# Attention maxima subtracted by rows of the stacked operands instead of by four products a unit

## What was changed

`maxima` writes its results eight columns further, so that the turned maxima come out on rows 8 to 15 of a 16-row block. `copy_maxima` no longer copies 8x128 values to `mT`: one `scalar_tensor_tensor` takes the minimum of the turned maxima with a per-row bound and multiplies by a table `takes` that is nonzero only where row, unit, head of the pair and half agree, and writes 16 rows of 8 blocks of 128 straight into rows 96 to 111 of the stacked queries. The stacked keys hold the constant `MAX_OFF` in rows 104 to 111, so the two score products of `scores_turned` subtract the maxima themselves. (In layer 1, rows 96 to 103 are rewritten with the constant of the key mask by the same instruction.) The four products a unit with `pick` are gone, the products of `scores_turned` contract 112 rows and those of `scores` 104 instead of 128, and the wait for the maxima stands behind the mask product.

```diff
--- before.py
+++ after.py
@@ -47,6 +47,9 @@
 KEY_OFF = 2.0 ** 15
 OFF_EXPERT = 2.0 ** 15
 ROWS_Q, ROWS_LO, ROWS_K, ROWS_AUG = 0, 32, 64, 96
+
+SCORE_ROWS, STACK_ROWS = ROWS_AUG + 8, ROWS_AUG + 16
+MAX_OFF = 61440.0
 
 
 class Signal:
@@ -177,8 +180,11 @@
         rstd = sb("rstd", [P, 4, SEQS], F32)
         shift = sb("shift", [P, 4, SEQS], F32)
         ptmp = [sb(f"ptmp{f}", [P, 3, SEQS], F32) for f in range(4)]
-        negmax = sb("negmax", [P, 2, 8], BF16)
-        mT = sb("mT", [P, 2, P], BF16)
+        negmax = sb("negmax", [P, 2, 16], BF16)
+
+
+        takes = sb("takes", [P, 2, 2, KT], F32)
+        at_most = sb("at_most", [P, 1], F32)
         rden = [sb(f"rden{l}", [P, HEADS], F32) for l in range(2)]
         att = sb("att", [P, 2, D], F32)
         lg = sb("lg", [P, SEQS, E], F32)
@@ -226,7 +232,6 @@
         id32 = sb("id32", [P, P], F32)
         id16 = sb("id16", [P, P], F16)
         idb = sb("idb", [P, P], BF16)
-        pick = sb("pick", [P, 8, P], BF16)
         expert_of = sb("expert_of", [P, E, 64], F16)
         iota8 = sb("iota8", [P, E], F32)
         iota8i = sb("iota8i", [P, E], I32)
@@ -267,7 +272,7 @@
             return ps[:, b, :].rearrange("p (t e q) -> p t e q", t=KT, e=2)
 
         O = ps[:, OB, 0:HEADS * VW].rearrange("p (h w) -> p h w", h=HEADS)
-        maxT = ps[0:8, OB, 320:384].bitcast(BF16)
+        maxT = ps[0:16, OB, 320:384].bitcast(BF16)
         rankp = ps[:, F[1], 0:(SEQS + 1) * E].rearrange("p (s e) -> p s e", e=E)
         countp = ps[:, F[1], 64:64 + SEQS]
 
@@ -531,7 +536,7 @@
                     sp.wait_ge(summed.sem, summed.at(i - 1, 1))
                     sp.dma_start(base_rows[i - 1], x_out[:, :, :]).then_inc(base_stored.sem, 16)
 
-            sp.wait_ge(stacks_cleared, 3)
+            sp.wait_ge(stacks_cleared, 6)
             turns(run_turn, sp.Fori)
             for part in range(2):
                 sp.dma_start(EW[part], experts_w[part]).then_inc(experts_loaded, 16)
@@ -562,12 +567,11 @@
         @block.gpsimd
         def _(pool):
             pool.memset(b2f[:, :], 0.0).then_inc(consts_made, 1)
-            zeroed = [(id32, 0.0), (id16, 0.0), (idb, 0.0), (pick, 0.0), (expert_of, 0.0), (before16, 1.0)]
+            zeroed = [(id32, 0.0), (id16, 0.0), (idb, 0.0), (takes, 0.0), (at_most, MAX_OFF * 60000.0), (negmax, 0.0), (expert_of, 0.0), (before16, 1.0)]
             for t, v in zeroed:
                 pool.memset(t[tuple(slice(None) for _ in t.shape)], v).then_inc(const_step, 1)
             for t, v in ((c_eps, LN_EPS), (c_1eps, 1.0 + LN_EPS), (c_eps2, LN_EPS * LN_EPS), (c_mhalf, -0.5), (c_zero, 0.0), (ones_q, S_X), (ones_kv, S_W)):
                 pool.memset(t[:, :], v).then_inc(consts_made, 1)
-            pool.memset(mT[:, :, :], 0.0).then_inc(consts_made, 1)
             pool.memset(zeros[:, :], 0.0).then_inc(consts_made, 1)
             pool.memset(ones16[:, :], 1.0).then_inc(consts_made, 1)
             for e in range(E):
@@ -583,8 +587,12 @@
             for t in (id32, id16, idb):
                 pool.affine_select(out=t[:, :], in_=t[:, :], compare_op=ALU.not_equal, fill=1.0, base=0,
                                    pattern=[[-1, P]], channel_multiplier=1).then_inc(consts_made, 1)
-            pool.affine_select(out=pick[:, :, :], in_=pick[:, :, :], compare_op=ALU.not_equal, fill=1.0, base=0,
-                               pattern=[[-1, 8], [0, P]], channel_multiplier=1).then_inc(consts_made, 1)
+            pool.affine_select(out=takes[:, :, :, :], in_=takes[:, :, :, :], compare_op=ALU.not_equal,
+                               fill=1 / MAX_OFF, base=-8, pattern=[[-4, 2], [-1, 2], [-2, KT]],
+                               channel_multiplier=1).then_inc(const_step, 1)
+            pool.wait_ge(const_step, len(zeroed) + 1)
+            pool.memset(takes[0:8, :, :, :], -KEY_OFF / 2.0 ** 34).then_inc(consts_made, 1)
+            pool.memset(at_most[0:8, :], -2.0 ** 34).then_inc(consts_made, 1)
             pool.affine_select(out=expert_of[:, :, :], in_=expert_of[:, :, :], compare_op=ALU.not_equal,
                                fill=OFF_EXPERT, base=-16, pattern=[[-1, E], [0, 64]],
                                channel_multiplier=1).then_inc(consts_made, 1)
@@ -603,6 +611,11 @@
                 pool.memset(KF[l][:, :], 0.0).then_inc(stacks_cleared, 1)
             pool.wait_ge(stacks_zeroed, 2)
             pool.wait_ge(stacks_cleared, 2)
+            for l in range(2):
+                pool.memset(KF[l][ROWS_AUG:P, :], MAX_OFF).then_inc(stacks_cleared, 1)
+            pool.wait_ge(stacks_cleared, 4)
+            pool.memset(KF[0][ROWS_AUG:ROWS_AUG + 8, :], 0.0).then_inc(stacks_cleared, 1)
+            pool.wait_ge(stacks_cleared, 5)
             pool.memset(QF[1][ROWS_AUG:ROWS_AUG + 8, :], KEY_OFF).then_inc(stacks_cleared, 1)
 
             chains = {f: Chain(pool, s_, n_) for f, s_, n_ in
@@ -777,7 +790,8 @@
                               skip_group_check=True)
                 for t in range(KT):
                     for e in range(2):
-                        mm = pe.matmul(by_heads(SQ)[:, t, e, :], QS[l][:, j, e, t, tok], KS[l][:, j, t, tok],
+                        mm = pe.matmul(by_heads(SQ)[:, t, e, :], QS[l][0:SCORE_ROWS, j, e, t, tok],
+                                       KS[l][0:SCORE_ROWS, j, t, tok],
                                        start=(l == 1 and t == 0 and e == 0), stop=True, skip_group_check=True)
                 mm.then_inc(s_ready[l].by(u), 1)
 
@@ -795,7 +809,6 @@
                 tok = slice(s * P, (s + 1) * P)
                 bank = ST[v % 2]
                 k = v // 2
-                pe.wait_ge(mt_ready[l].sem, mt_ready[l].at(g, k))
                 if two_before:
                     l_, g_, v_ = two_before
                     pe.wait_ge(exp_done[l_].sem, exp_done[l_].at(g_, (v_, 1)))
@@ -803,12 +816,12 @@
                     pe.matmul(ps[:, bank, :].rearrange("p (n q) -> p n q", n=4), maskb[:, s, :],
                               idb[:, :].unsqueeze(1).to_broadcast([P, 4, P]), start=True, stop=False,
                               skip_group_check=True)
-                for c in range(4):
-                    pe.matmul(by_heads(bank)[:, c // 2, c % 2, :], pick[:, 4 * (v % 2) + c, :], mT[:, k % 2, :],
-                              start=(l == 1 and c == 0), stop=False, skip_group_check=True)
+
+                pe.wait_ge(mt_ready[l].sem, mt_ready[l].at(g, k))
                 for t in range(KT):
-                    mm = pe.matmul(by_heads(bank)[:, t, :, :], KS[l][:, j, t, tok], QS[l][:, j, :, t, tok],
-                                   start=False, stop=True, skip_group_check=True)
+                    mm = pe.matmul(by_heads(bank)[:, t, :, :], KS[l][0:STACK_ROWS, j, t, tok],
+                                   QS[l][0:STACK_ROWS, j, :, t, tok],
+                                   start=(l == 1 and t == 0), stop=True, skip_group_check=True)
                 mm.then_inc(st_ready[l].by(v), 1)
 
             def values(l, g, v, seq_before, maxima_turned):
@@ -1406,12 +1419,17 @@
             def maxima(l, g, u):
                 k, r = divmod(u, 2)
                 dve.wait_ge(s_ready[l].sem, s_ready[l].at(g, u))
-                dve.tensor_reduce(negmax[:, k % 2, 4 * r:4 * r + 4], ps[:, SQ, :].rearrange("p (c k) -> p c k", c=4),
+                dve.tensor_reduce(negmax[:, k % 2, 8 + 4 * r:12 + 4 * r], ps[:, SQ, :].rearrange("p (c k) -> p c k", c=4),
                                   AX, ALU.max, negate=True).then_inc(max_done[l].by(u), 1)
 
             def copy_maxima(l, g, k):
                 dve.wait_ge(t_ready[l].sem, t_ready[l].at(g, k))
-                dve.tensor_copy(mT[0:8, k % 2, :], maxT).then_inc(mt_ready[l].by(k), 1)
+                s, j = divmod(2 * k, 4)
+                rows = QF[l][ROWS_AUG:STACK_ROWS, :].rearrange("p (b n) -> p b n", n=TOK)[:, 4 * j:4 * j + 8, s * P:(s + 1) * P]
+                dve.scalar_tensor_tensor(out=rows, in0=maxT.unsqueeze(1).to_broadcast([16, 8, P]), scalar=at_most[0:16, :],
+                                         in1=takes[0:16, :, :, :].rearrange("p j e t -> p (j e t)").unsqueeze(2)
+                                         .to_broadcast([16, 8, P]), op0=ALU.min, op1=ALU.mult)\
+                    .then_inc(mt_ready[l].by(k), 1)
 
             def add_ffn0(g, m):
                 dve.wait_ge(e_sums.sem, e_sums.at(g, m))
```

## What the kernel has to compute

```python
def attention(q, k, v, mask):                    # 128 sequences, 16 heads, 128 x 128 scores
    scores = einsum("bhqd,bhkd->bhqk", q, k) / sqrt(16)
    scores = where(mask_allows, scores, -1e9)    # layer 0; -inf in layer 1
    probs = softmax(scores, axis=-1)
    return einsum("bhqk,bhkd->bhqd", probs, v)

x = x + tanh(g_xattn[0]) * attention(layernorm(x), ctx, ctx, mask0)
x = x + tanh(g_ffn[0]) * top1_experts(layernorm(x))
x = x + tanh(g_xattn[1]) * attention(layernorm(x) @ q_w.T + q_b, ctx @ k_w.T + k_b, ctx @ v_w.T + v_b, mask1)
x = x + tanh(g_ffn[1]) * (shared(layernorm(x)) + top2_experts(layernorm(x)))
```

## Where the time went without the edit

| | |
|---|---|
| time, median of 3 | 4422.78 us (4422.36 to 4424.69) |
| the profiled execution | 4424.34 us, span 4422.6 us |
| TensorE busy / weight loads | 3498.2 us (79%) / 2573.5 us (58%) |
| VectorE busy | 2871.9 us (65%) |
| ScalarE busy | 2399.8 us (54%) |
| GpSimd busy | 2656.4 us (60%) |
| four products with `pick` (L807), busy | 413.6 us in 4096 products |
| copy of the maxima (L1414) | 512 copies of 201 to 214 ns |

### One profiled run, no edit

How to read it: one execution, slowest core, us unless ns; L and a number is a source line. 1 busy time by engine, 2 the same in 40 slices (tenths; PEclk the granted TensorE clock), 3 DMA queues, 4 the chain that set the end, 5 groups by cost and what they waited for, 6 DMA issues and landing times. The chain is left out here.

```text
span 4422.6 us, 116490 instructions
## 1 busy us (share of the span) xinstructions
PE 3498.2 (79%) x40080; PEld 2573.5 (58%) x40081; DVE 2871.9 (65%) x8100; ACT 2399.8 (54%) x4287; POOL 2656.4 (60%) x3097
## 2 busy tenths in 40 slices
PE   0898888888899988898898988889888759998000
PEld 0566666666666666666666666666666547776000
DVE  2577677777777776777777777767776555555333
ACT  1566666666666666666666666666666425554000
POOL 3466666666665666666666666666656455554776
PEclk9999999999999999999999999999999879999555
DMA  4333333333333333333333333333331144444666
GB/s 144 92 92 94 95 86 93 94 87 86 86 86 91 93 86 86 86 86 92 94 88 87 92 95 87 95 97 86 91 86 45 44 165 147 146 146 143 202 202 189
DMA packets 291134, 462.13 MB, mean 104 GB/s; under 512 B 39974, under 2 KB 164668, under 8 KB 289596
## 3 DMA queue, kind: packets, MB, share of 16 engines
q1 hardware_dynamic: 252220, 350.18, 28.5%
q0 software_dynamic: 38400, 104.91, 8.2%
HBM read 257.82 MB, written 178.26 MB: 99 GB/s over the span
## 5 line engine op out<-in xcount | busy, mean ns | idle before, releaser
L640 POOL TENSOR_TENSOR prob<-prob 128x512 f16<-128x512 f32 x1024 | 1206.8, 1188 | 185.0 <-ACT prob L1151 182.4
L1409 DVE TENSOR_REDUCE negmax<-ps 128x4 bf16<-128x512 f32 x1024 | 700.4, 684 | 617.8 <-PE ps L780 613.5
L1149 ACT ACTIVATE prob<-ps,lnP 128x512 f32<-128x512 f32 x1024 | 700.8, 684 | 236.0 <-PE ps L810 234.7
L1151 ACT ACTIVATE prob<-ps,lnP 128x512 f16<-128x512 f32 x1024 | 704.8, 688 | 0.0
L831 PE MATMUL ps<-V_h,prob 128*128 128x17 f16 x8192 | 468.9, 172 | 38.9 <-DVE mT L1414 30.8
L831 PEld LDWEIGHTS ps<-V_h,prob 128*128 128x128 f16 x8192 | 418.2, 97 | 108.8 <-issue 37.6
L780 PE MATMUL ps<-key_stack,query_stack 128*128 128x128 f16 x4096 | 410.9, 225 | 16.5 <-DMA query_stack<-queries_laid_out 10.0
L807 PE MATMUL ps<-mT,pick 128*128 128x128 bf16 x4096 | 413.6, 226 | 13.1 <-ACT prob L1151 11.9
L831 PE MATMUL ps<-V_l,prob 128*128 128x17 f16 x4096 | 409.1, 171 | 0.0
L810 PE MATMUL ps<-query_stack,key_stack 128*128 128x256 f16 x2048 | 408.5, 283 | 0.0
L716 POOL DMA_INDIRECT x_after_a<-slot_rows,ridx x272 | 257.5, 947 | 227.7 <-PE ps L1067 180.8
(11 more groups left out here) (281 smaller groups left out, 9346.4 us busy)
## 6 DMA issues: line engine op xcount, KB each, us to landing
query_stack<-queries_laid_out SPq DMA_DIRECT2D x384, 128.0 KB, 4.0
key_stack<-keys_laid_out SPq DMA_DIRECT2D x192, 256.0 KB, 3.8
ydram<-x_ln SPq DMA_DIRECT2D x136, 256.0 KB, 2.1
x_ln<-in_x SPq DMA_DIRECT2D x32, 512.0 KB, 4.1
ctx_in<-in_ctx SPq DMA_DIRECT2D x32, 512.0 KB, 3.8
queries_laid_out<-Q_h SPq DMA_DIRECT2D x64, 256.0 KB, 2.2
queries_laid_out<-Q_l SPq DMA_DIRECT2D x64, 256.0 KB, 2.5
x_in<-in_x SPq DMA_DIRECT2D x32, 512.0 KB, 5.4
```

Source lines behind the costliest of these rows:

```text
L640: pool.tensor_tensor(PL[:, v % 4, :], P32[:, v % 4, :], PH[:, v % 4, :], ALU.subtract)\
L1149: act.activation(P32[:, v % 4, :], src, ACT.Exp, bias=lnP[:, :], scale=scale)\
L1151: act.activation(PH[:, v % 4, :], src, ACT.Exp, bias=lnP[:, :], scale=scale)\
L1409: dve.tensor_reduce(negmax[:, k % 2, 4 * r:4 * r + 4], ps[:, SQ, :].rearrange("p (c k) -> p c k", c=4), AX, ALU.max, negate=True).then_inc ...
```

## Measured

Slower: a run takes 9.6% more time than it did.

The changed kernel takes 4847.3 us (median of 4, 4839.86 to 4851.67) for 4423.57 before: ratio 1.0956, 95% interval 1.0937 to 1.0975, so 424 us slower, and outside the range of the prediction.

The account below looks back on a forecast made before the run. The prediction took TensorE, busy 2587.7 of 2900 us in the loop over units, as the tightest engine. Its terms, 4423 - 235 + 240 - 30 + 60, gave 4458, stated as 4455 us, range 4330 to 4560.

Parts of the forecast that it names:

- TensorE is the tightest engine, so its products are worth their pitch: In the loop over units, removing four products a unit, 0.23 us by their pitch, saves 235 us over 1024 units.
- The length of the new operation: On VectorE, once per two units, the operation over 16x1024 elements takes 1.2 us, 1.0 more than the copy it replaces.
- Its wait in the even slots: TensorE's products with the values wait for the operation: 8.5 us a group against 1.0, 240 us more for 32 groups.
- What queues behind a busier VectorE: Later VectorE work (splits, divisions, statistics) queues behind the busier engine; with the 30 us of merging offset, it adds 60 us.
- merging with the wait for the normalised rows: About 1 us a group of the new wait may merge with TensorE's wait for ACT's normalised rows, 30 us back.
- The sum: Whole kernel: 4423 - 235 + 240 - 30 + 60 = 4458, say 4455 us, slightly slower; chance of slower 0.51.
- The strongest way to the other side: VectorE's idle time takes the operation, TensorE's waits replace old ones: half the saving stays, 4310 us; chance of faster 0.37.

## Looking back

### Why the prediction was wrong

**The main cause.** The change takes four products, 0.22 us a unit, off TensorE, where the saved time isn't kept, and puts 1.07 us per two units on VectorE, which TensorE waits for. The second is shown by the kernel before with only that much VectorE work added ahead of the copy of the maxima: 4756 us, 334 more. The first is shown by the kernel before with only the four products taken out: 4435 us for 4422, a ratio of 1.0027. In the whole changed kernel, the long operation cut from 1276 to 344 ns gives back 315 of the 424 us. The profiles say the same: TensorE's busy time did not fall (3498.2 us before, 3507.8 after, with 4096 products fewer), at a granted clock of 0.864 for 0.912, and its idle time grew by 406 us.

**TensorE is the tightest engine, so its products are worth their pitch: wrong, and the step that failed.** The prediction put 235 us on the saving (1024 units of 0.23 us, start to start). The pitch was read rightly and used wrongly: taking the products out of the kernel before, with nothing else, made it 13 us slower. TensorE was busy for 89% of the loop, but it is one of four engines that pass each unit round in order, and it waits for what the others send. Of the 235 us, 159 came back as waits of TensorE's products in the loop (489.5 to 648.7 us in all): for the divided outputs (48.0 to 107.2 us), for the context's low halves (45.6 to 64.5), and others. The remaining 89 us (235 + 13 - 159) aren't waits: TensorE's busy time fell by 149 us (3498.2 to 3349.2) and not by 235, so the products that were left took longer. That fits the granted clock, whose mean over the span fell from 0.912 to 0.885. By an estimate from these means, some 240 us more passed at 1.2 GHz, which costs at most some 120 us, if TensorE was busy through all of it. The Trainium skill's page "TensorE: Matmul & The Clock Gate", in "What's actually happening", says that the clock is throttled by default and that the engine's own activity releases it; by this rule, the trace agrees: 8 us in which TensorE was busy for 7.68 ran at a clock of 0.50 behind 8 us in which it was busy for only 3.62, and four empty products a unit raised the clock of the changed kernel from 0.864 to 0.908.

**The empty products are the strongest evidence.** With 4096 products of zeros in place of those removed, the changed kernel took 4794 instead of 4847 us. Had TensorE's work been the limit, they would have cost up to 235 us. The prediction held no term for the clock at all, although its rows showed it below full in the loop (0.95). Both the clock and the waits gave back, and they can't be split exactly: by the estimate from the mean clock, time at 1.2 GHz fell from 1316 to 881 us, and TensorE's busy time rose by 78 us only; its waits in the loop fell from 893.8 to 760.3 us.

**The length of the new operation: right.** Estimated 1.2 us, measured 1276 ns; on its 16 partitions it is as long as another `scalar_tensor_tensor` of the kernel before on 128x1024 elements, 1.28 us.

**Its wait in the even slots: right in mechanism and nearly in size.** The products with the values wait in every second slot until the operation is done. The prediction counted 8.5 us of this a group (its terms add to 8.6), 240 us more in all, in nine slots a group, 288 waits; the changed kernel had 280. The wait for it rose from 30.8 to 228.3 us, by 198, in the changed kernel, and by 238 us where about the same length stood ahead of the copy in the kernel before.

**What queues behind a busier VectorE: right in kind, mis-sized.** The prediction put some 60 us on it and took back 30 for merging with the wait for the normalised rows. In the kernel before, an operation of 1.07 us that nobody waits for, put behind the copy, cost 145 us. The merging is not shown clearly: the wait for the normalised rows went from 179.0 to 168.9 us in the changed kernel, 10 us for the 30 predicted.

**The sum.** 4423 - 235 + 240 - 30 + 60 gave 4458. By the runs: products +13, added VectorE work +334, makes 4770, if the two simply add. So of the 389 us between 4458 and 4847, 248 are the products' term (+13 for -235), 64 the added VectorE work (334 for 270), and 77 stay open. Part of the 77 shows with the operation cut to 344 ns too: the changed kernel then takes 4532 us, 97 above the kernel before without its products, and the two differ in the 104- and 112-row products, 0.14 us more an operation, the moved wait and 9 us of setup. The strongest way to the other side was that VectorE takes the work in its idle time. It failed, and the waits of the kernel before show why: VectorE's largest idle time lay ahead of the maxima, where it waited for TensorE, and the operation stood just behind them, where TensorE waited for it.

```profile
DVE negmax L1409 <- PE ps L780: 613.5, 380, 11.1
```

### What to carry to other kernels

In a loop that several engines walk in order, the busiest engine's share doesn't price its work: look for what its next input waits for, and check by taking the work out alone before paying for its removal elsewhere. Price a move between engines by the place of the added work in the chain: the same microsecond on VectorE cost 334 us in front of a release that is waited for, and 145 us behind it, though in two kinds of operation. And a thinner stream of products can lower TensorE's clock, as here from 0.912 to 0.885 of full speed, so a saving on that engine needs a term for it, from rows at both levels.

### What the runs showed of the hardware

A scalar_tensor_tensor of 840 elements took 1083 to 1086 ns with its tensor sources in PSUM and SBUF, and 1084 to 2764 ns, median 1399, with both in SBUF. In the latter run the 94 operations that no `tensor_tensor` of GpSimd overlapped took 1084 to 1087 ns, and the other 418 had a median of 1597 ns. A reduction with one SBUF source in the same place stayed at 1073 to 1076 ns. The Trainium skill's page "SBUF — State Buffer", in "Who interferes with whom", says that a VectorE instruction with two SBUF inputs contends with a GpSimd instruction that reads SBUF, while one with a single input, outside the two-port modes, does not. The three durations agree, and so does GpSimd's mean subtraction of the probabilities: 1188 ns before, 1322 with the two-source operation, 1180 with the reduction.

```profile
L640 POOL TENSOR_TENSOR prob<-prob 128x512 f16<-128x512 f32 x1024 | 1206.8, 1188 | 185.0 <-ACT prob L1151 182.4
L643 POOL TENSOR_TENSOR prob<-prob 128x512 f16<-128x512 f32 x1024 | 1341.9, 1322 | 146.9 <-ACT prob L1154 143.6
L641 POOL TENSOR_TENSOR prob<-prob 128x512 f16<-128x512 f32 x1024 | 1197.5, 1180 | 196.5 <-ACT prob L1152 194.1
```

Products contracted over 104 and 112 rows instead of 128 kept their pitch: four of 128 columns took 0.22 us from start to start of the next product in either kernel at full clock, and about 0.4 us at 1.2 GHz. And the changed kernel gained 53 us from 4096 products of zeros.
